# Gathers of un-normalised x rows, normalised in SBUF, in the first 7.5 iterations of a graph layer

**Profile.** One profiled execution on the slowest core, in us unless ns is written; L12 is line 12 of the kernel. 1 busy time (PEld: TensorE's weight loads), 2 busy tenths in 40 slices (PEclk: granted clock), 3 DMA queues, 4 the chain that ended last, 5 costly groups with the idle time before them and its releaser, 6 DMA issues.

```text
span 4648.6 us, 84335 instructions
## 1 busy us (share of the span) xinstructions
PE 3573.3 (77%) x21450; PEld 3350.1 (72%) x21451; DVE 1952.0 (42%) x6618; ACT 1053.3 (23%) x1720; POOL 3235.2 (70%) x3389
## 2 busy tenths in 40 slices
PE   2776766767767767768888888878788888869998
PEld 1666666666666666658888877878787887758887
DVE  8433333333333333334554454444444444463333
ACT  4100000000000000004333333333333333241111
POOL 5777777777777777767777777777777777604444
PEclk6766666666566666668988888898988888789999
DMA  8333333333333333334544444444444444435554
GB/s 281 113 113 111 113 112 112 112 111 112 112 112 111 112 112 112 113 96 122 148 146 143 145 142 146 143 146 140 146 144 145 146 142 145 122 129 175 179 178 148
DMA packets 248132, 626.46 MB, mean 135 GB/s; under 512 B 63398, under 2 KB 110459, under 8 KB 247491
## 3 DMA queue, kind: packets, MB, share of 16 engines
q0 software_dynamic: 170688, 492.87, 37.2%
q1 hardware_dynamic: 76930, 129.30, 7.8%
HBM read 519.25 MB, written 103.63 MB: 134 GB/s over the span
## 4 chain that ended last, share of the span: by engine, by line
POOL 56%; issue 19%; PE 17%; DMA 4%; DVE 2%; POOLq 1%; ACT 1%; DVEq 0%; SPq 0%; ACTq 0%
POOL rows L542 56%; PE pA L1325 8%; PE pA L1193 4%; DMA rows<-xn_scratch,idx 2%; DMA rows<-h_scratch,idx 1%; PE pB L1234 1%; PE pC L1315 1%; PE pB L1315 1%; PE pC L1216 1%; POOLq L328 1%; PE pT L1303 1%; DMA xn_scratch<-rows 0%; DMA rows<-in_x_dram 0%; DVE stats L754 0%; ACT aggT L696 0%
## 5 line engine op out<-in xcount | busy, mean ns | idle before, releaser
L1193 PE MATMUL pA<-S,rows 128*128 128x96 f32 x12544 | 2140.2, 344 | 957.7 <-DMA rows<-xn_scratch,idx 524.4
L1193 PEld LDWEIGHTS pA<-S,rows 128*128 128x128 f32 x12544 | 2020.3, 254 | 1087.7 <-DMA rows<-xn_scratch,idx 400.5
L542 POOL DMA_INDIRECT rows<-h_scratch,idx x1568 | 1496.0, 954 | 495.0 <-issue 486.2
L542 POOL DMA_INDIRECT rows<-xn_scratch,idx x1568 | 1492.7, 952 | 484.3 <-issue 479.1
L866 DVE TENSOR_SCALAR S<-iota_p,tdst,twgt 128x96 f32<-128x96 f32 x3168 | 875.7, 349 | 9.2 <-issue 8.9
L915 DVE TENSOR_TENSOR aggT<-aggT,pA 128x192 f32 x784 | 274.2, 350 | 1252.6 <-PE pA L1193 1116.0
L924 DVE TENSOR_TENSOR zb<-pZ,brow 128x256 f32<-128x256 f32 x198 | 84.1, 425 | 860.8 <-issue 625.7
L625 ACT ACTIVATE stage<-aggT 128x256 f32 x196 | 81.7, 417 | 1390.2 <-DVE aggT L915 1372.6
L1234 PE MATMUL pB<-work,w 128*128 128x128 f32 x3232 | 386.6, 278 | 0.0
L1325 PE MATMUL pA<-aggT,work 128*128 x1680 | 382.0, 381 | 0.0
L1234 PEld LDWEIGHTS pB<-work,w 128*128 128x128 f32 x3232 | 370.1, 192 | 0.0
(11 more groups left out here) (178 smaller groups left out, 2226.5 us busy)
## 6 DMA issues: line engine op xcount, KB each, us to landing
pay_scratch<-work SPq DMA_DIRECT2D x98, 512.0 KB
rows<-xn_scratch,idx POOLq DMA_INDIRECT x1568, 2.8
rows<-h_scratch,idx POOLq DMA_INDIRECT x1568
h_scratch<-work SPq DMA_DIRECT2D x98, 128.0 KB
pay_scratch<-work SPq DMA_DIRECT2D x98, 128.0 KB
work<-in_x_dram SPq DMA_DIRECT2D x97, 128.0 KB
rows<-in_x_dram SPq DMA_DIRECT2D x24, 512.0 KB, 5.7
xn_scratch<-rows SPq DMA_DIRECT2D x24, 512.0 KB, 6.3
```

The lines of the kernel that those rows point to most:

```text
L542: pool.indirect_dma_start(rows[:, s, t, :], None, source, bass.IndirectOffsetOnAxis(at, 0))\
L1193: last = mm(to[:, k * W:(k + 1) * W], rows[:, slot, t, k * P:(k + 1) * P], Sx[:, t, :], start=(t == 0), stop=(t == T - 1))
```

**Old kernel.**

| what | value |
|---|---|
| median of 3 executions | 4644.95 us (4643.78 to 4647.49) |
| the profiled execution, its own time | 4650.56 us |
| its span in the trace | 4648.6 us |
| busy: PE / PE weight load / DVE / ACT / POOL | 77 / 72 / 42 / 23 / 70 % of the span |
| 0 to 40 us: DVE / POOL busy, share of the DMA engines, GB/s | 31.7 / 16.1 us, 0.93, 334 |
| 200 to 500 us: DVE / ACT / POOL busy, share of the DMA engines, GB/s | 98.0 / 22.7 / 227.2 us, 0.39, 112 |
| 200 to 500 us: PE busy, its granted clock | 211.5 us, 0.64 |
| chain that ended last, largest part | POOL, the gathers' line L542: 56% of the span |

**Reference program.**

```python
def reference(x, src, dst, edge_weight, W1, b1, W2, b2, ffn...):
    xn = _layernorm(x)                                   # 12500 x 256
    h = elu(segment_sum((xn @ W1)[src] * edge_weight[:, None], dst) + b1)
    h = elu(segment_sum((h @ W2)[src] * edge_weight[:, None], dst) + b2)
    x = x + h
    f = _layernorm(x)
    H = gelu(f @ ffn_W1 + ffn_b1, approximate=False)     # 12500 x 1024
    probs = softmax(H @ ffn_Wg + ffn_bg)
    e = argmax(probs)                                    # one of 8 experts for each row
    return x + probs[e] * (H @ ffn_Wd[e] + ffn_bd[e])
```

**Change tried.**

- POOL gathers directly from `x`, not from `xn_scratch`, in the first 7 iterations and the first half of the eighth (60 groups, 240 indirect DMAs). It starts once the 12 pieces of the edge tables are copied; the tables' own work is put first in the program, and the source table is transposed first.
- Rows so fetched are normalised in their slot: DVE takes their statistics by pairs of groups, ACT the root and then all 8 tiles of the pair, and PE waits for ACT's normalisation instead of the gather.
- In the same 14 halves x is also read in 14 chunks of 896 rows (7 tiles of 128), normalised by DVE and ACT and written to `xn_scratch`; ACT issues these transfers. All the stores have to be complete before the second half of the eighth iteration is gathered.
- These 14 halves have no ticks. A second word of the register table (`A1`) holds the ends of layer 0's ticks: two blocks for each half from then on, until they have caught up with the old ends.
- Where the loop is entered, ACT takes both pairs' roots and normalises the first pair ahead of the chunk's root. The clearing of `aggT` is on ACT alone, and less of `work` is cleared.
- Layer 1 and all behind it are unchanged.

```diff
+            pool.wait_ge(s_tcopied, 3 * GCH)
+            with pool.Fori(0, RAWI // 2) as q:
+                for par in range(2):
+                    iteration(0, x, 2 * q + par, par)
+            iteration(0, x, RAWI - 1, (RAWI - 1) % 2)
+            gathers(0, x, RAWI, RAWI % 2, 0)
+            pool.wait_ge(s_xst, 16 * LNC + 1)
+            gathers(0, xn_d, RAWI, RAWI % 2, 1)
+            with pool.Fori((RAWI + 1) // 2, ITERS // 2) as q:
+                for par in range(2):
+                    iteration(0, xn_d, 2 * q + par, par)
+            iteration(0, xn_d, ITERS - 1, (ITERS - 1) % 2)
...
+            def row_root(pair, s):
+                act.wait_ge(s_var, pair + 1)
+                act.activation(std[:, s:s + 2, :], mv[:, s:s + 2, :, 1], ACT.Sqrt, bias=epsc[:, :]).then_inc(s_std, 1)
+            def row_normalise(pair, s):
+                act.wait_ge(s_nmr, pair + 1)
+                for n in range(2):
+                    for t in range(T):
+                        last = act.activation(rows[:, s + n, t, :], rows[:, s + n, t, :], ACT.Identity,
+                                              bias=nmr[:, s + n, t:t + 1], scale=rstd[:, s + n, t:t + 1])
+                    last.then_inc(s_na, 1)
...
+            with act.Fori(0, RAWI) as i:
+                for half in range(2):
+                    h = 2 * i + half
+                    ahead = (1 - half) * HALF
+                    hold(act, s_xst, 16 * h + 1)
+                    load_chunk(h + 1, 1 - half)
+                    row_root(2 * h + 2, ahead)
+                    row_normalise(2 * h + 2, ahead)
+                    chunk_normalise(h, half)
+                    chunk_store(h, half)
+                    chunk_root(h + 1)
+                    row_root(2 * h + 3, ahead + 2)
+                    row_normalise(2 * h + 3, ahead + 2)
...
+                dve.wait_ge(s_tcopied, GCH)
+                dve.wait_ge(s_tbl_clear, 3)
+                for at in range(AHEAD):
+                    stage_idx(0, at, at)
...
+            tc.then(v.tensor_scalar(A1[:, 0:NH], tnum[0:1, 0:NH], 2.0, -2.0 * (LNC - 2), ALU.mult, ALU.add))
+            tc.then(v.scalar_tensor_tensor(out=A1[:, 0:NH], in0=A1[:, 0:NH], scalar=0.0, in1=A[:, 0:NH],
+                                           op0=ALU.max, op1=ALU.min))
...
+            def row_statistics(pair, s, value):
+                for n in range(2):
+                    dve.wait_ge(s_gath[0][s + n], value)
+                    for t in range(T):
+                        last = v.bn_stats(stats[:, s + n, t, :], rows[:, s + n, t, :])
+                last.then_inc(s_st, 1)
+                hold(dve, s_st, pair + 1)
+                for n in range(2):
+                    for t in range(T):
+                        last = v.bn_aggr(mv[:, s + n, t, :], stats[:, s + n, t, :])
+                last.then_inc(s_var, 1)
+            def row_scales(pair, s):
+                dve.wait_ge(s_std, pair + 1)
+                v.reciprocal(rstd[:, s:s + 2, :], std[:, s:s + 2, :]).then_inc(s_rstd, 1)
+                dve.wait_ge(s_rstd, pair + 1)
+                v.scalar_tensor_tensor(out=nmr[:, s:s + 2, :], in0=mv[:, s:s + 2, :, 0], scalar=-1.0,
+                                       in1=rstd[:, s:s + 2, :], op0=ALU.mult, op1=ALU.mult).then_inc(s_nmr, 1)
+            def chunk_statistics(c, buf):
+                dve.wait_ge(s_xin, 16 * (c + 1))
+                for t in range(LNT):
+                    last = v.bn_stats(xstats[:, t, :], xc[buf][:, t, :])
+                last.then_inc(s_xs, 1)
+                hold(dve, s_xs, c + 1)
+                for t in range(LNT):
+                    last = v.bn_aggr(xmv[:, t, :], xstats[:, t, :])
+                last.then_inc(s_xvar, 1)
...
+                if layer == 0:
+                    for pair in range(HALF // 2):
+                        row_statistics(pair, 2 * pair, 16 * T)
+                    for pair in range(HALF // 2):
+                        row_scales(pair, 2 * pair)
+                    chunk_statistics(0, 0)
+                    chunk_scales(0)
+                    with dve.Fori(0, RAWI) as i:
+                        for half in range(2):
+                            h = 2 * i + half
+                            ahead, value = (1 - half) * HALF, (i + half + 1) * (16 * T)
+                            ovf, _, _ = half_flags(dve, 0, h)
+                            with dve.If(ovf > 0):
+                                wide_groups(0, h)
+                            row_statistics(2 * h + 2, ahead, value)
+                            edges_pair(0, h, 0)
+                            row_scales(2 * h + 2, ahead)
+                            chunk_statistics(h + 1, 1 - half)
+                            row_statistics(2 * h + 3, ahead + 2, value)
+                            edges_pair(0, h, 2)
+                            row_scales(2 * h + 3, ahead + 2)
+                            chunk_scales(h + 1)
+                            stage_idx(0, h + AHEAD, (i & 1) * 2 + half)
+                with dve.Fori(0 if layer else RAWI, ITERS) as i:
...
+            with pe.Fori(0, RAWI) as i:
+                for half in range(2):
+                    half_of(0, i, half, True, None)
+            pe.wait_ge(s_na, HALF * (LNC + 1))
```

More of the change, by code:

```diff
@@ L87, in bass_gnn_then_routed_ffn @@
     KWIN = (N - 1) // W
[L88 to L91, removed]
+    LNT = 7
+    LNR = LNT * P
+    LNC = NB // LNT
+    RAWI = LNC // 2
+    LNSHORT = LNC * LNR - N
     assert NH - 1 + LEAD >= NB
@@ L155, in bass_gnn_then_routed_ffn @@
         hout = payh[:, 0:C]
+        xc = [work[:, at:at + LNT * C].rearrange("p (t c) -> p t c", t=LNT) for at in (0, 2 * HID + C)]
+        assert LNT * C <= 2 * HID and 2 * HID + C + LNT * C <= 16 * C
         bstat = sb("bstat", [P, 6])
@@ L160, in bass_gnn_then_routed_ffn, with of_logits @@
         LG = sb("LG", [P, NB + DEPTH + 1, NX])
+        lgflat = LG[:, :, :].rearrange("p b e -> p (b e)")
+        lg0 = 0
+        def of_logits(*shape):
+            nonlocal lg0
+            n = 1
+            for d in shape:
+                n *= d
+            lg0 += n
+            assert lg0 <= (NB + DEPTH + 1) * NX
+            return lgflat[:, lg0 - n:lg0]
+        stats = of_logits(SLOTS, T, 6).rearrange("p (s t k) -> p s t k", s=SLOTS, t=T)
+        mv = of_logits(SLOTS, T, 2).rearrange("p (s t k) -> p s t k", s=SLOTS, t=T)
+        std, rstd, nmr = (of_logits(SLOTS, T).rearrange("p (s t) -> p s t", s=SLOTS) for _ in range(3))
+        xstats = of_logits(LNT, 6).rearrange("p (t k) -> p t k", t=LNT)
+        xmv = of_logits(LNT, 2).rearrange("p (t k) -> p t k", t=LNT)
+        xstd, xrstd, xnmr = (of_logits(LNT) for _ in range(3))
         epsc = sb("epsc", [P, 1])
@@ L246, in bass_gnn_then_routed_ffn @@
         s_tbl_clear = sem("tables_cleared")
[L247 to L255, removed]
+        s_st = sem("row_statistics_taken")
+        s_var = sem("row_variance_ready")
+        s_std = sem("row_std_ready")
+        s_rstd = sem("row_rstd_ready")
+        s_nmr = sem("row_scales_ready")
+        s_na = sem("rows_normalised")
+        s_xin = sem("x_chunk_loaded")
+        s_xs = sem("x_chunk_statistics_taken")
+        s_xvar = sem("x_chunk_variance_ready")
+        s_xstd = sem("x_chunk_std_ready")
+        s_xrstd = sem("x_chunk_rstd_ready")
+        s_xnmr = sem("x_chunk_scales_ready")
+        s_xna = sem("x_chunk_normalised")
+        s_xst = sem("x_chunk_stored")
         s_aggclear = sem("aggT_cleared")
@@ L401, in _ @@
[L401 to L423, removed]
+            tables = ((rsrc_i, src, s_rows[0]), (rdst_i, dst, s_rows[1]), (rwgt, edge_weight, s_rows[2]))
+            def body(to, frm, done):
+                sp.dma_start(to[:, 0:GCH - 1, :],
+                             frm[0:BODY * GE].rearrange("(c p e) -> p c e", p=P, e=GE)).then_inc(done, 16)
@@ L426, in _ @@
+            tail(*tables[0])
+            tail(*tables[1])
+            body(*tables[2])
+            tail(*tables[2])
             for to, frm in ((wg1, gnn_W1), (wg2, gnn_W2), (w1, ffn_W1),
@@ L516, in _ @@
                           allow_small_or_imprecise_dtypes=True).then_inc(s_const, 1)
[L519 to L549, removed]
@@ new lines, in gathers @@
+            def gathers(layer, source, i, par, half):
+                for u in range(HALF):
+                    s = half * HALF + u
+                    if u == 0:
+                        hold(pool, s_idx[layer], 2 * i + half + 1)
+                    hold(pool, s_mm[layer], SLOTS * i + s + 1)
+                    for t in range(T):
+                        at = idx[:, 2 * par + half, u, t:t + 1]
+                        pool.indirect_dma_start(rows[:, s, t, :], None, source,
+                                                bass.IndirectOffsetOnAxis(at, 0))\
+                            .then_inc(s_gath[layer][s], 16)
@@ new lines, in iteration @@
+            def iteration(layer, source, i, par):
+                for half in range(2):
```

(188 more changed lines are left out.)

119 lines of the change are left out of this document (59 added, 60 removed).

**Predicted.** POOL's issue of gathers was taken to bound layer 0. An earlier start (-50 us), first-slot stall (+4), DVE allowance (+4) and last-store wait (+10) summed to -32 us: 4613 us, range 4594 to 4642 us.

**Outcome.** New time over old: 0.9973, so close to no change.

| | before | after |
|---|---|---|
| median of 10 executions each | 4645.4 us (4643.7 to 4649.58) | 4633.53 us (4628.33 to 4639.38) |
| ratio, 95% interval | | 0.9973, 0.9964 to 0.9983 |
| the profiled execution, its own time | 4650.56 us | 4628.33 us |
| its span | 4648.6 us | 4626.6 us |

The kernel became 11.9 us faster. In what follows the raw stage is the stretch of the 14 halves whose rows are gathered straight from x (from 27.1 to about 376 us), and a raw half is one of them. The profiled execution of after is the fastest of its ten and that of before lies above its ten, so the two traces lie 22 us apart. This has to be kept in mind when positions are subtracted.

A forecast was written before the change was run, and what follows sets the result against it.

The forecast's parts named there:

- The bound: Layer 0: POOL's issue of gathers, one every 1.257 us without a real pause, sets its time; layer 1 only shifts.
- The start: Ahead of the first gather: table load (about 11 us) and twelve transposes remain; first gather near 38 us, 50 us earlier.
- The first slot: After the first 32 gathers: first slot comes free close to 80 us, a stall of about 4 us.
- DVE's raw half: Each of 14 halves: DVE 17.6 us plus 1 to 3 us, POOL 20.1 us; 0.3 us a half allowed, 4 us.
- The wait for the last store: End of the raw halves: 14th chunk normalised only in the last one, so its store wait costs some 10 us once.
- The catching up of the ticks: Halves after the raw ones: ticks left out are caught up two to a half, where DVE has room; no term in the sum.
- The other side: Raw halves 24 us long from mutual DVE and ACT waits: 55 us, 4664 us with both stalls; slower by over 0.2%: 0.09.

**Why the prediction was right in direction and wrong in size.**

**What made the measured outcome.** The first gather came 60.8 us earlier, but the kernel gained only 11.9 us. Most of the rest was given back because DVE waited for its own code in the raw stage, the 14 halves that are gathered straight from x. Its loop over two such halves, some 530 instructions long, stood still for 8.0 to 8.9 us each of the six times it turned back, and a turn took 45.8 us against 40.2 us of gathers. With the unused code for overflow windows and the branch over it taken out of that loop (some 250 instructions left) the pause vanished, and the kernel took 4592.08 us instead of 4633.53 us. With the loop written out seven times, the branches over the overflow code kept, it took 4599.85 us. In each of the six pauses the queue that loads instructions carried two packets, and with DVE's loop alone made short its packets between 60 and 330 us fell from 35 to 4.

**The bound.** The prediction said that POOL's issue of gathers, one every 1.257 us, bounds layer 0, and that layer 1 only shifts. That holds for most of the layer: the other layer took 1972.7 us from its first to its last gather before and 1967.7 us after. It didn't hold in the raw stage, where DVE led.

**The start.** The first gather was expected at 38 us and came at 27.1 us. The source table had landed by 8.2 us, not 11, and the transposes took 12.3 us of PE, not 17.0: a mean of 342 ns each where before it was 420. PE's granted clock was 0.83 in the first 40 us after, and before it was 0.56 from 40 to 80 us, where all but the first of this work had stood. PE's waits between the transposes, which the sum had at 9.8 us, shrank to 0.8 us; that was the largest part. The start gave 60.8 us instead of 50.

**The first slot.** A stall of 4 us was expected before the first slot could be refilled; there was none. The first products began at 58.4 us, and POOL was busy for 30.2 us in both windows of 40 us from 40 to 120 us, as in its steady state.

**DVE's raw half: the step that failed.** The prediction put DVE's work at 17.6 us a raw half, added 1 to 3 us "for waits and registers", called DVE "nearly level with POOL" and allowed 4 us for all 14 halves. That allowance for DVE's idle time is the term that was sized wrong: it held nothing for a pause where the loop turns, and the six turns ran 34 us over. The work was right: from the statistics at 337.77 us to the end of the cast at 355.76 us it was 18.0 us with all its small waits. But the mean half took 22.9 us, as the turn of the loop added 8 us to every second one and the branch in its middle 1.6 us to the others. The products came late, and the gathers from x lost 17.5 us instead of 8 (the 4 us here and the 4 us at the first slot). The same pauses also delayed the last chunk. The profile of before had the warning. Between 200 and 320 us DVE had this wait ahead of its first operation of a tick (us in total, times, longest):

```profile
DVE zb L924 <- issue: 19.1, 5, 5.6
```

In each of its three longest gaps (5.4 to 5.6 us) the instruction queue carried two packets too. There it cost nothing, for POOL led and DVE had room. The prediction summed only what was busy and left this out, on an engine that the change was about to fill.

**The wait for the last store.** It was sized at 10 us and measured 29.8 us. As a term of its own the size was right: with DVE's loop written out it was 9.6 us, and 9.7 us with the overflow code taken out of the loop. The other 20 us were DVE's delay again. Nor was all of it a cost: with only this wait moved behind 16 more gathers from x (four groups, which that kernel multiplies un-normalised) the kernel gained 13.4 us, since POOL then waited 6.1 and 13.3 us for products instead.

**The catching up of the ticks.** Two ticks a half were expected to cost nothing. With DVE's loop written out and the wait for the store moved as well, the first gather came 61.5 us earlier and the kernel was 58.8 us faster than before, so they cost about 3 us at most.

**The other side.** The strongest way to slower was a raw half of 24 us through waits between DVE and ACT, with both stalls, at 4664 us. The half came to 22.9 us, near to it, but by another mechanism. Each turn of two halves ran 5.6 us over, six times, 34 us in all. Of this 17.5 us showed as stalls of the gathers from x, and the rest in the wait for the last store, which was 20 us longer than with the loop written out. The kernel was still not slower, because the start had given 60.8 us; with the 50 us that were expected and the 47 us that were lost (17.5 and 29.5), only 3 us would have been left. That the direction came out clearly is owed to that miss, and so in part to luck.

In the Trainium skill, "Runtime: NRT & Kernel Launch", section "Instruction fetch mechanics", says that an engine's instructions are refilled in blocks of 256, two of which it holds for most engines, and that a taken branch whose target lies outside them has to fetch it by DMA first. The traces agree: the branch back over some 530 instructions paused with a packet of the instruction queue in each gap, the one over some 250 did not pause, and between 60 and 330 us that queue's packets went from 35 to 4. How many instructions an engine holds, and whether the limit lies at the page's figures, no run here shows.

**What to carry to other kernels.**

An "issue" gap at a loop's branch in an engine with room is free only as long as the engine has room. Before work is moved onto such an engine, add its pause for each turn to the sum of its operations, and look at how much code lies in the loop, branches that are never taken included. A wait that looks large in a trace (29.8 us here) is worth only what the next wait leaves of it (13.4 us).

**What the runs showed of the hardware.**

- A loop of DVE with some 530 instructions stood still for about 7 us in two gaps at each turn, 3.85 us at the branch back and 3.15 us at the following forward branch over some 130 instructions, each with one packet of the instruction queue in it; with some 250 instructions and no forward branch neither gap was there.
- The loop written out, about five times the length, cost less than the loop: 21.8 us of idle "issue" time ahead of the row statistics instead of 63.1 us. The pauses left were 1.3 to 1.9 us at each forward branch.
- The raw stage moved 195 to 199 GB/s with the loop written out, against 112 GB/s in steady layer 0 before, and POOL's gathers kept their 0.95 us and their spacing. Contention with the chunk transfers did not show in them.
